# A mixture-of-experts layer behind two attentions: three first layers of tiles ahead of the last rows' router, routing one tile later

## The edit

TensorE's order before, by step: t=0: first layer 0, last rows half 0, turn 2, hidden half 0; t=1: first layer 1, turn 3, last rows half 1; t=2: first layer 2, turn 4, hidden half 1; t=3: first layer 3, second layer 0, turn 5, logits. After: t=0: first layer 0, last rows half 0, turn 2; t=1: first layer 1, turn 3, hidden half 0; t=2: first layer 2, turn 4; t=3: first layer 3, last rows half 1, second layer 0, hidden half 1, turn 5; t=4: first layer 4, second layer 1, turn 6, logits. ScalarE makes the SiLU of tile 0 ahead of the high half of the last two sequences' rows, and the SiLU of tiles 1 and 2 ahead of the copy and the tanh of half 1. VectorE makes hidden half 0 before the low half of those rows, and half 1's pieces a step later. `CHOOSE`, `NEW_COUNTS`, `NEW_LANES` are one higher: the choice and the whole routing of the last rows come one tile later. The second layer of tile 0 waits for the copy of the last rows' second half as well (they share the bank `tpA`).

```diff
-CHOOSE, NEW_COUNTS, NEW_LANES = 3, 6, 8
+CHOOSE, NEW_COUNTS, NEW_LANES = 4, 7, 9
...
# ScalarE
             for t in range(TILES + 1):
                 if t > 0:
                     silu(t - 1)
-                if t == 0:
-                    last_high(1)
+                if t == 2:
+                    last_turned(1)
+                if t == 3:
+                    last_hidden(1)
                 if t + 2 < TILES:
                     take(t + 2)
-                if t == 0:
+                if t == 1:
                     last_hidden(0)
-                if t == 1:
-                    last_turned(1)
-                if t == 2:
-                    last_hidden(1)
+                    last_high(1)
...
# VectorE
                 if t == 0:
+                    last_hidden(0)
                     rows_low_half(1)
                 if 2 <= t < TILES + 2:
                     hidden_low(t - 2)
-                if t == 0:
-                    last_hidden(0)
-                if t == 1:
+                if t == 2:
                     last_turned(1)
-                if t == 2:
+                if t == 3:
                     last_hidden(1)
...
# TensorE
-                if t < LAG - 1:
+                if t == 1:
+                    turn(3)
+                    last_hidden(0)
+                if t < LAG:
                     for m in range(MC):
                         addresses(then, m)
                 if t == LAG:
+                    last_rows(1)
                     pe.wait_ge(split_in, 64)
                     pe.wait_ge(b2_lo_in, 16)
+                    pe.wait_ge(tpA_free, TPA * G + 2)
                 if t >= LAG:
                     old = column(t - LAG)
                     second_layer(t - LAG, words[old // STEPS][old % STEPS], then)
...
-                if 0 < t < TILES - 2:
+                if t == LAG:
+                    last_hidden(1)
+                if 1 < t < TILES - 2:
                     turn(t + 2)
-                if t == 0:
-                    last_hidden(0)
-                if t == 1:
-                    last_rows(1)
-                if t == 2:
-                    last_hidden(1, then)
-                if t == 3:
+                if t == 4:
                     last_logits()
```

More of the change, by code:

```diff
@@ L1886, in last_rows, with last_hidden @@
                     last.then_inc(full, 1)
-            def last_hidden(h, then=None):
+            def last_hidden(h):
                 t = slice(h * 2 * P, (h + 1) * 2 * P)
@@ L1896, in last_hidden @@
                         .then_inc(ov_full, 1)
-                    if then is not None:
-                        addresses(then, 2 * m)
-                        addresses(then, 2 * m + 1)
             def last_logits():
```

## The program it belongs to

```python
t = x.reshape(b * f, d)                         # after layernorm
logits = silu(t @ rw1 + rb1) @ rw2 + rb2        # router, 8 experts
vals, idx = top_k(logits, 2)
w = softmax(masked)                             # weights of the two chosen
eh = silu(einsum('td,edh->teh', t, ew1) + eb1)  # 8 experts, 256 -> 512
eo = einsum('teh,ehd->ted', eh, ew2) + eb2      # 512 -> 256
y = t + einsum('te,ted->td', w, eo)
x = x + y
```

## Where the time went without the edit

| | us |
|---|---|
| median of 3 runs | 473.0 (472.33 to 474.54) |
| the profiled execution | 473.96 |
| its span in the trace | 472.1 |
| TensorE busy | 441.8 (94%) |
| VectorE busy | 343.8 (73%) |
| ScalarE busy | 278.1 (59%) |
| mean granted clock of TensorE | 0.985 |
| first matmul of tile 0 / of tile 4 / of tile 20 | 326.53 / 343.65 / 396.59 |

### One profiled run, no edit

How to read it: one execution, slowest core, us unless ns; L and a number is a source line. 1 busy time by engine, 2 the same in 40 slices (tenths; PEclk the granted TensorE clock), 3 DMA queues, 4 the chain that set the end, 5 groups by cost and what they waited for, 6 DMA issues and landing times.

```text
span 472.1 us, 12262 instructions
## 1 busy us (share of the span) xinstructions
PE 441.8 (94%) x4204; PEld 302.6 (64%) x4204; DVE 343.8 (73%) x863; ACT 278.1 (59%) x719; POOL 165.1 (35%) x169
## 2 busy tenths in 40 slices
PE   8899999999999999999999999798899999999970
PEld 3454568765467855556876544777766787888840
DVE  5765667796866888775779688997578875555576
ACT  3565566346548626646734664573766777787740
POOL 1320233040034031023305002234456876777540
PEclk9999999999999999999999999999899999999995
DMA  7921000316310042540031612647123247222656
GB/s 265 397 83 47 1 1 3 133 41 206 103 56 0 0 133 90 176 136 2 1 106 50 203 60 76 258 149 247 47 64 117 74 150 267 75 82 83 181 206 248
DMA packets 20433, 54.51 MB, mean 115 GB/s; under 512 B 3381, under 2 KB 9790, under 8 KB 19616
## 3 DMA queue, kind: packets, MB, share of 16 engines
q1 hardware_dynamic: 16352, 43.34, 26.0%
q0 software_dynamic: 3744, 9.47, 6.9%
q10 hardware_dynamic: 288, 1.05, 0.6%
HBM read 37.00 MB, written 17.76 MB: 116 GB/s over the span
## 4 chain that ended last, share of the span: by engine, by line
PE 67%; DVE 15%; issue 5%; DMA 4%; POOL 3%; ACT 2%; DVEq 1%; SPq 1%; ACTq 0%; POOLq 0%
PE pj L1550 13%; PE pair L1550 12%; PE op L1844 8%; PE tpA L1952 3%; PE pair L1952 3%; PE pj L1816 2%; PE pj L1942 2%; DMA bias<-in_xbias 2%; PE pair L1942 2%; PE sc L1779 2%; PE op L1942 2%; PE sc L1942 2%; PE sc L1550 2%; DMA cst<-rows,src_row 2%; PE sc L1659 2%
## 5 line engine op out<-in xcount | busy, mean ns | idle before, releaser
L730 ACT ACTIVATE p<-sc,nm 128x128 f32<-128x128 f32 (+1 forms) x128 | 42.0, 342 | 35.9 <-DVE nm L1372 35.6
L1550 PE MATMUL pj<-up,up_f 128*128 128x512 f16 x240 | 58.4, 379 | 3.6 <-DVE rope L996 2.3
L1550 PE MATMUL pair<-up,up_f 128*128 128x512 f16 x240 | 58.3, 379 | 0.5 <-DVE down L1376 0.5
L521 POOL DMA_INDIRECT cst<-rows,src_row x39 | 47.7, 1224 | 27.3 <-DVE gate L1307 7.3
L532 POOL DMA_INDIRECT picked<-wch,dst_row x39 | 40.4, 1037 | 24.3 <-issue 9.2
L1550 PEld LDWEIGHTS pj<-up,up_f 128*128 128x128 f16 x240 | 22.5, 98 | 31.7 <-DVE rope L996 3.8
L1550 PEld LDWEIGHTS pair<-up,up_f 128*128 128x128 f16 x240 | 23.2, 98 | 28.3 <-DVE rope L996 1.5
L1844 PE MATMUL op<-wch,outs 128*128 128x256 f16 x240 | 40.3, 273 | 0.0
L464 POOL TENSOR_TENSOR rstd<-veps,nhalf 128x4 f32<-128x4 f32 (+1 forms) x14 | 13.2, 941 | 73.9 <-DVE veps L833 73.4
L564 ACT ACTIVATE up_f<-sc 128x512 f16<-128x512 f16 x39 | 23.2, 596 | 18.1 <-PE sc L1739 17.9
L1844 PE MATMUL op<-wcl,outs 128*128 128x256 f16 x120 | 32.7, 273 | 0.0
(11 more groups left out here) (298 smaller groups left out, 1121.2 us busy)
## 6 DMA issues: line engine op xcount, KB each, us to landing
raws<-in_staged SPq DMA_DIRECT2D x12, 512.0 KB, 5.2
split<-halved SPq DMA_DIRECT2D x12, 512.0 KB, 4.0
down<-split SPq DMA_DIRECT2D x4, 1024.0 KB, 6.2
rows<-row SPq DMA_DIRECT2D x4, 528.0 KB, 3.3
up<-in_ctx SPq DMA_DIRECT2D x4, 512.0 KB, 5.8
v<-in_w SPq DMA_DIRECT2D x2, 1024.0 KB, 10.4
resid<-outs SPq DMA_DIRECT2D x4, 512.0 KB
up<-split SPq DMA_DIRECT2D x1, 2048.0 KB, 9.5
```

The source lines that it names most:

```text
L521: pool.indirect_dma_start(got[s], None, rows[0:known * L], bass.IndirectOffsetOnAxis(src_row[:, t:t + 1], 0), bounds_check=known * L - 1, ...
L730: last = act.activation((p2[:, 0], p2h)[s][:, i, :], logit(s)[:, i, :], ACT.Exp, bias=nm2[:, s, i:i + 1], scale=1.0, accum_out=sum2[:, s, ...
L1550: last = pe.matmul(out, w(c), v(c), start=(i == 0), stop=(i == len(terms) - 1))
```

## Measured

Run time stayed within half a per cent, up by 0.29%.

| | before | after |
|---|---|---|
| median | 473.5 us (21 runs) | 474.88 us (21 runs) |
| ratio | | 1.0029 (1.0016 to 1.0041) |
| span of the profiled execution | 472.1 us | 473.3 us |
| first layers of tiles 1, 2, 3, in us after tile 0's | 7.73, 10.46, 13.34 | 3.78, 8.15, 10.13 |
| of tiles 4, 7, 11 | 17.12, 27.31, 41.70 | 17.05, 28.58, 42.62 |

The change makes the kernel 1.4 us slower. The rows on first layers come from the two profiled executions. They show where the time goes: TensorE is 3.2 us ahead at tile 3, level again at tile 4, 1.3 us behind at tile 7 and 1.7 us at tile 13. From there most tiles take 2.97 us in both; 0.7 us comes back at tile 20, where the kernel before waited for a gather and this one does not.

The account below looks back on a forecast made before the run. TensorE was taken to set the pace from tile 0's first layer on, except at the entry. Idle time saved 1.4 us, plus clock 1.5, minus new wait 1.5: 1.4 us less, 471.6 us, range 469.6 to 473.6.

Parts of the forecast that it names:

- TensorE sets the pace, except at the entry: From tile 0's first layer on, TensorE bounds the kernel, except for its 2.19 us idle at the entry.
- 0.8 us of the 2.19 us stays, 1.4 us saved: At the entry, tile 1's first layer and a transpose fill TensorE's idle 2.19 us; 0.8 us remains, 1.4 us saved.
- The clock stays up, 1.5 us: At the entry, a short gap leaves TensorE's clock up: 1.2 us on hidden half 0, 0.3 on tile 1's first layer.
- A new wait of 1.5 us for tile 0's low half: After first layer 3, TensorE waits about 1.5 us for tile 0's hidden_low, behind VectorE's last-rows work and two gates.
- Tile 4 starts about 2 us sooner: After the entry, tile 4 starts about 2 us sooner, with the logits' 0.6 us still to do.
- The way to the other side: Strongest case for slower: late choice of experts and held-up gathers, 3 us of new waits, 475 us or so.
- Its first half: VectorE's choice of experts, with tile 0's weighing in front, holds up the hidden halves of tiles 2 and 3.
- Its second half: The late residual transfer, already costing 0.50 us at one gather, then holds up two gathers.
- The chances: Whole kernel: faster by over 0.5% 0.27, within 0.5% 0.65, slower by over 0.5% 0.08.
- The routing one tile later costs nothing: Routing of the last rows one tile later has a tile of slack at tile 17's gather, so costs nothing.

## Afterwards

### Why the prediction was wrong

**The main cause.** The prediction was 1.4 us less, 471.6 us (469.6 to 473.6). The change made the kernel 1.4 us slower, 474.88 against 473.5 us, because TensorE runs behind VectorE's hand-overs for most of the stretch from tile 4 to tile 13, and the new order starts VectorE's dense work there later. Hidden half 1 of the last rows was put behind the second layer of tile 0; that second layer waits for VectorE's low half of the SiLU, which now stands behind half 0's four operations. So half 1 reached VectorE late: VectorE was idle for 3.92 us before it (1.93 us before the change), and the choice of experts began 21.56 us after tile 0 instead of 17.41. The order puts the choice one tile later, which at the later pace would be 2.97 us; it was 4.15 us, 1.18 us more. The dense stretch from the choice to the row numbers grew by 0.51 us (28.80 to 29.31 us). The two add up to 1.69 us, the delay of tile 13's first layer (50.25 - 48.56 us). This sum is bookkeeping along one chain. What shows the cause is a run: with hidden half 1 in front of that second layer, all else as changed, the kernel took 473.41 us, 0.9991 (0.9976 to 1.0006) of the time before, and no loss is left. How much of this gain is the earlier choice, and how much the second layer of tile 0 that no longer runs slowly behind a wait (1.30 instead of 1.79 us), is open.

**That TensorE follows VectorE there.** Between tiles 3 and 8 of the changed kernel, four second layers (tiles 3, 5, 6, 8) start 0.13 to 0.14 us after VectorE's low half is done; from tile 10 on more than 1 us lies between. And work was added to VectorE: 2.86 us of extra operations in the dense stretch made the kernel 2.7 us slower than 2.87 us of the same in the idle gap ahead of half 1 (478.34 against 475.64 us).

**"TensorE sets the pace, except at the entry": wrong, and the step that failed.** TensorE looked full in that stretch of the kernel before (8.00 us busy of 8.00 between 366 and 374 us), but from tile 4 to tile 13 a tile took 3.49 us on average instead of the 2.97 us of later. The prediction summed TensorE's waits at the entry, and put the delay of VectorE's work at nothing. Putting tile 1's first layer alone into the idle 2.19 us of the kernel before shows what those waits are worth: tile 1 was 3.94 us earlier, tile 3 0.12 us, and the time unchanged (1.0005, 0.9992 to 1.0018).

**"0.8 us of the 2.19 us stays, 1.4 us saved": mis-sized.** In its place stand 0.75 us of issue and 1.28 us for the gather of tile 3, 2.03 us in all. The prediction named that gather but had its landing about 1 us too early, and it had no term for the 0.75 us. The transpose of tile 3 and its copy moved behind hidden half 0 gave a ratio of 1.0006 (0.9990 to 1.0021) instead of 1.0029.

**"The clock stays up, 1.5 us": right in size.** Hidden half 0 took 1.30 instead of 2.51 us and tile 1's first layer 1.50 instead of 1.83 us. The granted clock was 1.00 between 330 and 334 us, where it had been 0.69, and 0.50, the lower of its two levels (1.2 GHz), in 331.70 to 334.30, behind the idle 2.19 us. The run with tile 1's first layer moved alone had this gain too, and its time did not change.

**"A new wait of 1.5 us for tile 0's low half": right in kind**, 1.14 us, plus about 0.5 us in the second layer behind it (next section but one). But the prediction counted it as a wait of TensorE and stopped, and did not follow what that second layer holds back.

**"Tile 4 starts about 2 us sooner": wrong.** It started 0.07 us sooner, with the logits (0.65 us) still to do.

**The way to the other side** gave "475 us or so", close to the measured 474.88, but from 3 us of other waits: that nearness is in part luck. Its first half, the choice behind a tile's weighing that holds up low halves, happened at tile 3 alone: TensorE waited 0.99 us for that low half (at 352.46), and none for tile 2's, where the kernel before had waited 0.34 us. Its second half, the gathers hit by the residual transfer, did not come: that wait of 0.50 us vanished. The chances hold less against it: a ratio of 1.0029 lies within the 0.5% that was given 0.65.

**"The routing one tile later costs nothing": not contradicted.** With the routing a tile later and half 1 moved forward, the kernel lost nothing (0.9991). Counts and table put back one tile gave 475.55 us, 1.0037 (1.0024 to 1.0051), no better, but this puts them into one step of VectorE with the weights. The choice itself was not moved back alone.

The Trainium skill, page "Perfetto Trace Analysis", section "Optimization Strategy", says that a kernel may have regimes in which the most-contended engine changes. This trace agrees: in the kernel before VectorE was busy 27.36 of 33 us between 343 and 376 us, and 8.95 of 16 us between 408 and 424 us, where a tile took 2.97 us. The same page, section "Identifying the Most-Contended Engine", warns that matmul busy time does not tell how near TensorE is to its limit, and names the busy share of its weight loads as one of two better measures. Here too it agrees: the matmuls were busy 8.00 of 8.00 us in 366 to 374 us at 3.4 to 3.9 us a tile, while the weight loads were busy 5.83 of 8.00 us there (73%) and 13.14 of 16 us (82%) between 408 and 424 us.

### What to carry to other kernels

TensorE can look "always busy" and still not set the pace. Compare its time per tile with the least that it reaches elsewhere in the same kernel. Where it takes longer, look at each hand-over from another engine: if TensorE starts right behind it, tile after tile, that engine releases it. Then ask of a reordering when that engine gets the first piece of its dense work, and not only how much idle time of TensorE it fills. The same useless operation put once into the stretch and once into the engine's idle gap shows in two runs whether that engine has slack there.

### What the hardware showed beyond this

A second layer that starts right behind its wait for VectorE's low half runs slower than one that does not. In the changed kernel, pairs of its matmuls, first behind the wait of 1.14 us (it began at 339.37; the pairs are 0.57, 0.38 and 0.44 us apart), then one without a wait (0.32 and 0.33 us apart):

```profile
339.94 0.38 PE L1947 MATMUL tpA<-down,up_f 128*128 x1
...
340.32 0.38 PE L1947 MATMUL tpA<-down,up_f 128*128 x1
...
340.76 0.38 PE L1947 MATMUL tpA<-down,up_f 128*128 x1
...
344.53 0.38 PE L1947 MATMUL pair<-down,up_f 128*128 x1
...
344.85 0.38 PE L1947 MATMUL pair<-down,up_f 128*128 x1
...
345.18 0.38 PE L1947 MATMUL pair<-down,up_f 128*128 x1
```

It is so along the whole loop of the changed kernel: the second layers that start 0.13 to 0.14 us after the low half take 1.69 to 1.84 us from the first to the last matmul, those that start 1 us or more after it 1.30 us. The program has the address computations of the next tile between these pairs. That they are hidden only while TensorE's sequencer is ahead, and stand open after a wait, would fit, as would the 0.75 us of issue ahead of tile 1's first layer, where such computations stand too. One place in the trace speaks for it: the last tiles have no next tile and so no such computations between the pairs, and there tile 37's second layer, in the kernel before, keeps the fast pace behind a wait of 0.43 us:

```profile
454.85 0.38 PE L1952 MATMUL pair<-down,up_f 128*128 x1 [0.43 <-DVE up_f L1295]
...
455.17 0.38 PE L1952 MATMUL pair<-down,up_f 128*128 x1
...
455.50 0.38 PE L1952 MATMUL pair<-down,up_f 128*128 x1
```

No run was made to try it.

The granted clock does not follow from the length of an idle stretch alone: behind the idle 2.19 us at the entry it was 0.50, while behind the idle 2.33 us in the kernel with the extra work in the dense stretch (at 369.09) it stayed at 1.00.

The gather of tile 3, issued at 327.73 us, was waited for until 332.71 us, 5 us; other transfers kept the DMA queues busy beside it.
